# Language-model tower with a sorted expert stage: the last attention group written out with row and index tiles of its own

## The edit

The body of group 15 is no longer the common function: each engine has its own written-out order for it, in which the gate of group 14 stands earlier, the second pair's transposes and products follow more closely, and some results go to other PSUM banks, so that fewer of them share one. The last group has its own tiles `rows_last` and `slot_last`; ScalarE fills the rows, the destinations are written once at the start of the program, and the waits of the last group's index, weight and row writes on `rows_sent` are gone. The 67 unread matmuls before the expert stage become 50. In the first expert round three unread matmuls are replaced by the first two of the second step's four `up` products; the other two follow where all four stood. `own_sub` is the second half of the old `softmax` on VectorE, called at the same place in the common body.

```diff
...
+        def ends_at(g):
+
+            return isinstance(g, int) and g == NG - 1
+
+        def gate_bank(g):
+
+            return ps_tok if isinstance(g, int) and g >= NG - 2 else ps_g1
+
+        def z_bank(g, p):
+
+            return ps_scores if ends_at(g) and p == 1 else ps_z
+
+        def probs_bank(g, b):
+
+            return ps_g0 if ends_at(g) and b % 2 else ps_pt
...
+                src, at = (rows_last, slot_last) if ends_at(g) else (rows, slot_u)
                 if first == 0:
                     wait(pool, w_put, g + 1)
                     wait(pool, slotu_ready, g + 1)
-                    wait(pool, dest_next, g + 1)
+                    if ends_at(g):
+                        wait(pool, rows_filled, NG)
+                    else:
+                        wait(pool, dest_next, g + 1)
                     passed_by(pool)
                 for i in range(first, last):
                     b, k = i // 2, i % 2
                     pool.indirect_dma_start(
-                        sorted_rows, bass.IndirectOffsetOnAxis(ap=slot_u[:, k, b:b + 1], axis=0),
-                        rows[:, k, b, :], None).then_inc(rows_sent, 16)
+                        sorted_rows, bass.IndirectOffsetOnAxis(ap=at[:, k, b:b + 1], axis=0),
+                        src[:, k, b, :], None).then_inc(rows_sent, 16)
...
+            for par in range(2):
+                step(pool.iota(rows_last[par * HALF:(par + 1) * HALF, :, :, ROW - 1:ROW].bitcast(I32),
+                               pattern=[[NTOK, 2], [P, GB], [0, 1]], base=(NG - 1) * GB * P + par, channel_multiplier=2))
...
             body(NG - 1)
+            fill(NG - 2)
             route(NG - 2)
-            fill(NG - 2)
-            send(NG - 2, 0, 4)
-            send(NG - 2, 4, 8)
-            fill(NG - 1)
-            send(NG - 1, 0, 4)
-            send(NG - 1, 4, 8)
+            send(NG - 2, 0, 8)
+            send(NG - 1, 0, 8)
...
+            g = NG - 1
+            scores(g, 0)
+            values(g, 0)
+            diagonal(g)
+            values(g, 2)
+            project_out(g - 1, 1)
+            values(g, 1)
+            scores(g, 1)
+            gate_y(g - 1)
+            turn_probs(g, 0)
+            turn_probs(g, 1)
+            gate(g - 1)
+            attend(g, 0)
+            values(g, 3)
+            attend(g, 1)
+            turn_probs(g, 2)
+            own_key(g, 0)
+            turn_probs(g, 3)
+            attend(g, 2)
+            rank(g - 1)
+            turn_z(g, 0)
+            attend(g, 3)
+            own_key(g, 1)
+            project_out(g, 0)
+            turn_z(g, 1)
+            project_out(g, 1)
+            wait(pe, h2_ready[0], NG)
+            keep_streaming(ps_z[:, 0, :], 9)
+            gate_y(g)
+            keep_streaming(ps_z[:, 0, :], 2)
+            gate(g)
+            keep_streaming(ps_z[:, 0, :], 13)
+            rank(g)
...
-            keep_streaming(ps_scores[:, 0, :], 67)
+            keep_streaming(ps_z[:, 0, :], 50)
...
+            def up(i, q, experts, us=range(4)):
+                if 0 in us:
+                    wait(pe, *ago(xt_ready, i, q, 0))
+                    wait(pe, *ago(hid_ready, i, q, 2))
+                    passed_by(pe)
                 bank = (ps_scores, ps_z)[q % 2]
-                for u, e in enumerate(experts):
+                for u in us:
+                    e = experts[u]
                     for part in (ew12_high, ew12):
                         last = mm(bank[:, u // 2, u % 2 * 2 * HID:(u % 2 + 1) * 2 * HID],
                                   x_t[:, q % 2, u, :].bitcast(F32R),
                                   part[:, bass.ds(e * (2 * HID), 2 * HID)].bitcast(F32R),
                                   start=(u % 2 == 0 and part is ew12_high))
-                last.then_inc(up_psum[q % 2], 1)
...
+                    if first and q == 1:
+                        up(i, 1, experts[1], (2, 3))
+                    else:
+                        experts[q] = experts_of(i * QB + q)
+                        up(i, q, experts[q])
...
-                        keep_streaming(ps_tok[:], 3)
+                        experts[1] = experts_of(i * QB + 1)
+                        up(i, 1, experts[1], (0, 1))
                         down(i, 0, experts[0])
...
+            def fill_last():
+                wait(act, y2_ready, NG)
+                wait(act, pool_const, PADS_AT)
+                act.activation(rows_last[:, :, :, 0:D], y2[:].unsqueeze(1).broadcast_to([P, 2, GB, D]), ACT.Copy)\
+                   .then_inc(rows_filled, 1)
...
-                wait(dve, rows_sent, g * 128)
-                dve.tensor_copy(rows[:, :, :, D], wt[:]).then_inc(w_put, 1)
+                if not ends_at(g):
+                    wait(dve, rows_sent, g * 128)
+                dve.tensor_copy((rows_last if ends_at(g) else rows)[:, :, :, D], wt[:]).then_inc(w_put, 1)
...
-                wait(dve, rows_sent, g * 128)
-                dve.tensor_copy(slot_u[:], slot_f[:]).then_inc(slotu_ready, 1)
+                if not ends_at(g):
+                    wait(dve, rows_sent, g * 128)
+                dve.tensor_copy((slot_last if ends_at(g) else slot_u)[:], slot_f[:]).then_inc(slotu_ready, 1)
...
-            body(NG - 1)
-            add_attention(NG - 1, 1)
-            gate_stats(NG - 1)
-            gate_norm(NG - 1)
-            gate_logits(NG - 1)
-            split_weights(NG - 2)
-            gate_first(NG - 1)
-            gate_second(NG - 1)
-            slot_base(NG - 1)
-            slots(NG - 1)
-            weigh_picks(NG - 1)
-            split_weights(NG - 1)
+
+            g = NG - 1
+            row_maxima(g, 0)
+            add_attention(g - 1, 1)
+            softmax(g, 0)
+            gate_stats(g - 1)
+            own_sub(g, 0)
+            own_values(g, 0)
+            gate_norm(g - 1)
+            row_maxima(g, 1)
+            softmax(g, 1)
+            gate_logits(g - 1)
+            own_sub(g, 1)
+            gate_first(g - 1)
+            gate_second(g - 1)
+            denominators(g, 0)
+            normalize(g, 0)
+            own_values(g, 1)
+            weigh_picks(g - 1)
+            slot_base(g - 1)
+            slots(g - 1)
+            split_weights(g - 2)
+            denominators(g, 1)
+            normalize(g, 1)
+            add_attention(g, 0)
+            split_weights(g - 1)
+            add_attention(g, 1)
+            gate_stats(g)
+            gate_norm(g)
+            gate_logits(g)
+            gate_first(g)
+            gate_second(g)
+            weigh_picks(g)
+            slot_base(g)
+            slots(g)
...
+            split_weights(NG - 1)
...
```

More of the change, by code:

```diff
@@ L161, in lm_tower_kernel @@
         rows = sb("rows", [P, 2, GB, ROW])
+        rows_last = sb("rows_last", [P, 2, GB, ROW])
         y2 = sb("y2", [P, GB, D])
@@ L177, in lm_tower_kernel @@
         slot_u = sb("slot_u", [P, 2, GB], U32)
+        slot_last = sb("slot_last", [P, 2, GB], U32)
         dmx = sb("dmx", [P, GB])
@@ L302, in lm_tower_kernel @@
         N_EMBED, N_TOK, N_ATT = 16 * 6, 16 * 9, 16 * 16
-        ZEROS_AT, IDENT_AT, TOK_AT, ONES_AT, CAUSAL_AT, PC, PADS_AT = 1, 3, 7, 8, 13, 38, 47
+        ZEROS_AT, IDENT_AT, TOK_AT, ONES_AT, CAUSAL_AT, PC, PADS_AT = 1, 3, 7, 8, 13, 38, 49
         EMBED_AT, TABLE_AT, FILM_AT, W2_AT, QKV_T_AT, KEY_AT, QKV_W_AT, QKV_AT, WO_AT = 1, 10, 11, 19, 20, 21, 22, 24, 32
@@ L794, in turn_probs @@
                 wait(pe, p_ready[p], g + 1)
-                wait(pe, (diag_ready, pt_ready[0], pt_ready[1], zt_ready[0])[b], g + 1)
+                if ends_at(g):
+                    wait(pe, (diag_ready, v_ready[2], pt_ready[0], pt_ready[1])[b], g + 1)
+                else:
+                    wait(pe, (diag_ready, pt_ready[0], pt_ready[1], zt_ready[0])[b], g + 1)
+                bank = probs_bank(g, b)
                 for j in range(4):
                     c, at = j // 2, (2 * par + j % 2) * P
-                    last = pe.transpose(ps_pt[:, j * P:(j + 1) * P], probs[:, p, c, at:at + P], ident[:])
+                    last = pe.transpose(bank[:, j * P:(j + 1) * P], probs[:, p, c, at:at + P], ident[:])
                 last.then_inc(pt_psum, 1)
@@ L805, in attend @@
                 wait(pe, v_ready[b], g + 1)
-                wait(pe, h2_ready[1 - b // 2], g + b // 2)
+                if ends_at(g) and b >= 2:
+                    wait(pe, sub_ready[1], NG)
+                else:
+                    wait(pe, h2_ready[1 - b // 2], g + b // 2)
                 w = 2 * (DH + 1)
+                bank = z_bank(g, b // 2)
                 for j in range(4):
-                    last = mm(ps_z[:, par, j * w:(j + 1) * w], probs_t[:, par, j, :], v_odd[:, b, j, :, :],
+                    last = mm(bank[:, par, j * w:(j + 1) * w], probs_t[:, par, j, :], v_odd[:, b, j, :, :],
                               start=(j == 0), stop=False)
@@ L819, in own_key @@
                     at = slice(par * HALF, (par + 1) * HALF)
```

(86 more changed lines are left out.)

## The computation

```
h = token_layer(ids, mask, rel_dist)          # embeddings, neighbour sum, two small layers
h = h + attention(layernorm(h))               # 8 heads of 32; a token sees odd earlier tokens and itself
x = layernorm(h)
probs = softmax(x @ gate_w + gate_b)          # 16 experts
top_probs, top_idx = top_k(probs, 2); top_probs /= sum(top_probs)
out = h + sum_k top_probs[k] * (silu(x @ w1[e_k]) * (x @ w2[e_k])) @ w3[e_k]      # hidden 128
```

## Baseline

| | |
|---|---|
| median of 3 runs | 695.75 us (694.02 to 698.42) |
| profiled execution | 698.43 us, span 696.7 us |
| busy share of the span | TensorE 82%, VectorE 60%, GpSimd 55%, ScalarE 51% |
| mean granted TensorE clock | 0.934 of full speed |
| 450 to 460 us | TensorE busy 4.12 us of 10, granted clock 0.89 |
| 460 to 470 us | TensorE busy 8.15 us of 10, granted clock 0.77 |
| 470 to 480 us | TensorE busy 9.32 us of 10, granted clock 1.00 |
| the sixteen pad writes, issue on SyncE and ScalarE | from 460.8 us, 8.24 us and 7.77 us |
| GpSimd between the first and second send of group 14 | 3.07 us |

### Profiler output for the unedited kernel

The page is one execution under the profiler, slowest core; times in us unless marked ns, Lnnn a source line. Parts: engine busy times, 40 slices in busy tenths (PEclk is TensorE's granted clock), DMA queues, the critical chain, the costliest instruction groups (busy, mean ns, idle before and its releaser), DMA issues. The chain is left out here.

```text
span 696.7 us, 15606 instructions
## 1 busy us (share of the span) xinstructions
PE 573.9 (82%) x3962; PEld 445.8 (64%) x3963; DVE 416.8 (60%) x1133; ACT 353.5 (51%) x850; POOL 380.5 (55%) x485
## 2 busy tenths in 40 slices
PE   3879999899999999999998988769988888888700
PEld 2557777777767767777777766425677657667500
DVE  4654887877887787787787787521333334343305
ACT  1346775775786686676676676202433333343300
POOL 6521244744744654664574535360677777777750
PEclk9969999999999999999999999989978898998955
DMA  3920110210110220120120000022252222220019
GB/s 78 186 66 1 32 40 17 54 45 9 54 48 6 54 50 12 46 52 21 35 61 11 13 23 24 17 52 37 55 177 58 59 57 56 51 56 27 27 52 331
DMA packets 74755, 37.43 MB, mean 54 GB/s; under 512 B 54054, under 2 KB 66726, under 8 KB 74598
## 3 DMA queue, kind: packets, MB, share of 16 engines
q1 hardware_dynamic: 63382, 25.44, 16.2%
q0 software_dynamic: 8704, 9.06, 3.9%
q10 hardware_dynamic: 2640, 2.58, 1.1%
HBM read 22.73 MB, written 14.32 MB: 53 GB/s over the span
## 5 line engine op out<-in xcount | busy, mean ns | idle before, releaser
L612 POOL DMA_INDIRECT expert_out<-y_rows,ends x144 | 139.6, 969 | 65.4 <-issue 40.3
L568 POOL DMA_INDIRECT sorted_rows<-rows,slot_u x128 | 132.8, 1037 | 51.5 <-issue 40.4
L439 POOL TENSOR_TENSOR weighted<-rel_sb,adj_f 128x512 f32<-128x512 f32 x16 | 24.0, 1499 | 96.5 <-PE bank L670 96.4
L622 PE MATMUL ps_z<-v_odd,probs_t 128*128 128x66 f32 x512 | 64.8, 275 | 0.3 <-DVE resid L1606 0.2
L622 PEld LDWEIGHTS ps_z<-v_odd,probs_t 128*128 128x128 f32 x512 | 60.8, 191 | 2.1 <-issue 0.4
L1338 ACT ACTIVATE x_t<-bank 128x512 fp32r<-128x512 f32 x36 | 21.5, 598 | 64.6 <-PE bank L999 64.6
L1204 ACT ACTIVATE probs_t<-bank 128x512 f32<-128x512 f32 x64 | 38.2, 597 | 30.1 <-PE bank L799 28.9
L1187 ACT ACTIVATE v_odd<-bank 64x128 f32<-64x128 f32 x128 | 35.3, 276 | 28.6 <-PE bank L622 27.1
L622 PE MATMUL ps_scores<-causal,ident_b 128*128 128x512 bf16 x172 | 45.7, 395 | 3.4 <-DVE bo_rows L1418 1.9
L799 PE MATMUL bank<-ident,probs 128*128 128x128 f32 x256 | 40.2, 280 | 8.9 <-ACT probs_t L1204 7.9
L622 PE MATMUL bank<-ew_sb,probs 128*128 x288 | 45.2, 308 | 1.7 <-ACT probs L1344 1.2
(11 more groups left out here) (256 smaller groups left out, 1463.9 us busy)
## 6 DMA issues: line engine op xcount, KB each, us to landing
pads<-sorted_rows SPq DMA_DIRECT2D x142, 33.0 KB, 1.8
rel_sb<-_fside_BSS_rel_dist_dram SPq DMA_DIRECT2D x32, 128.0 KB
ids_sb<-in_x_dram SPq DMA_DIRECT2D x16, 200.0 KB
expert_out<-y_rows,ends POOLq DMA_INDIRECT x144, 2.2
ew<-in_L_ffn_w_dram SPq DMA_DIRECT2D x4, 512.0 KB, 10.2
sorted_rows<-rows,slot_u POOLq DMA_INDIRECT x128
out_dram<-resid SPq DMA_DIRECT2D x32, 64.0 KB
resid<-out_dram ACTq DMA_DIRECT2D x1, 2048.0 KB
```

Of the source, the lines that this page charges most:

```text
L439: pool.tensor_tensor(weighted[:].rearrange("p b (two t) -> p b two t", two=2), rel_sb[:].rearrange("p b (t two) -> p b two t", two=2), adj ...
L568: pool.indirect_dma_start(sorted_rows, bass.IndirectOffsetOnAxis(ap=slot_u[:, k, b:b + 1], axis=0), rows[:, k, b, :], None).then_inc(rows_ ...
L612: pool.indirect_dma_start(expert_out, bass.IndirectOffsetOnAxis(ap=ends[:, q, u, 1:2].bitcast(U32), axis=0), y_rows[:, q, u, :], None).the ...
L622: return pe.matmul(out, lhsT, rhs, start=start, stop=stop, skip_group_check=True)
```

## A guess before measuring

The prediction took one chain through group 15's index cast, sends and rows as the bound, not any engine's throughput. Its terms, 7.7 + 2.3 + 1, about 11 us, gave 685.0 us, range 681.5 to 689.5.

## Measured

The edit saved 1.4% of the run time.

The kernel after took 686.41 us (median of 4 runs, 685.93 to 686.61) against 695.84 us (4 runs, 694.02 to 698.42), a ratio of 0.9861 with a 95% interval of 0.9829 to 0.9893. Timed again on another occasion it took 687.93 us against 696.53 us, ratio 0.9866 (0.9850 to 0.9883). It is 1.3 to 1.4% faster, by 8.6 to 9.4 us. The profiled execution has a span of 684.5 us where before had 696.7.

What follows compares the result with a forecast made beforehand.

Steps and rivals of the forecast that it cites:

- The chain through the last group bounds this stretch: Between last attention and first expert products, one chain and no engine's throughput bounds; the index cast waits 4.79 us on shared tiles.
- The sends of group 14 come some 4 us earlier: Written-out body puts group 14's gate, ranks and slots some 4 us earlier, freeing GpSimd by about 452 us.
- The last group's own order gains 1.5 to 2 us, less 0.7 us: Group 15: tighter order of its second pair gains 1.5 to 2 us; weights now ahead of the slots cost 0.7 us.
- The split rows are there 7.7 us sooner: Group 15's sends start near 452.5 us, 7.5 us sooner; its split rows are there near 468 us instead of 475.75.
- the prediction's rival: Group 14's sends stay late, pad writes wait last, TensorE at half clock: about 698 us; no separate chance, within 1% 0.14.
- The 50 fillers no longer overshoot the rows, which saves 2.3 us: Before the expert stage, fifty fillers take 11.6 us instead of 15.56, ending shortly before the rows; saves 2.3 us of overshoot.
- Halving the second step's products saves about 1 us: In the first expert round, halving the second step's up products takes off about 1 us.
- The clock stays full: From last attention to first expert products, TensorE's clock should stay full as idle time before the table shrinks; no loss counted.

## Review

### Why the prediction was right, and where a step of it failed

The main cause of the gain is that the last group's sends of sorted rows begin 7.0 us sooner, counted from the first row maximum of that group (the anchor below): 29.5 us after it instead of 36.5 us. Two things make that. With the own row and index tiles alone the sends began 3.2 us sooner and the kernel took 690.82 us (before: 696.02 us). With the whole change except these tiles, so with the written-out body on the shared tiles, they began 4.3 us sooner and it took 689.78 us. Body and tiles together, without the two smaller parts (50 instead of 67 unread matmuls, called fillers here, and the halved up products), took 688.88 us against 696.53 us; the whole change took 687.93 us on that occasion and 686.41 us on the first.

Point by point:

- **The chain through the last group bounds this stretch.** Right. The cast of the indices had waited 4.79 us for the sends of the group before it, and that wait is gone; rows, transposes and first scatter all moved forward with the sends. What the wait consisted of also showed: the sends of a group end on GpSimd, and the semaphore comes 1.2 us after that, 2.20 us after the last one's start. The Trainium skill, "DMA: Bandwidth & Descriptors", section "Anatomy of one DMA — SWDGE (gpsimd) path", gives about 2.0 us of fixed cost for a DMA of GpSimd, most of it the confirmation that the write has landed. By that, the trace's 2.20 us agrees, while the last send of the last group took 3.3 us to land in the kernel after.
- **The sends of group 14 come some 4 us earlier.** Right: 15.9 us after the anchor instead of 20.4 us. The pause of about 3.07 us between the first two of them stayed in every kernel that was profiled, with either order of the body, and cost nothing after the change, because the last of them ended as the next group's indices were ready (448.82 us both).
- **The last group's own order gains 1.5 to 2 us, less 0.7 us.** Right. Its last residual sum came 1.7 us sooner (19.1 us after the anchor, before 20.7 us), and the path from there to the summed indices grew by 0.55 us.
- **The split rows are there 7.7 us sooner.** Mis-sized a little: 6.9 us (52.2 to 45.3 us from the anchor). Most of it is that the sends began 7.0 us sooner and not 7.5 us. Besides, the last send landed 3.3 us after its start, and the pad writes, which the prediction's rival had feared as the last wait, were done only 0.2 us before it. So sends that began still sooner, with the pad writes where they are, would have gained about 0.2 us here (an estimate from these two landings).
- **The 50 fillers no longer overshoot the rows, which saves 2.3 us.** Right in size, wrong in what did it: TensorE had turned to the rows 2.3 us after they were split, and now 0.15 us after. But the three kernels with the own tiles and 67 fillers show 0.1 to 0.3 us as well. There the 67 took 14.6 us and not 15.6 us, and they began 14.2 to 14.8 us before the rows were split instead of 13.2 us. The shorter run was not needed.
- **Halving the second step's products saves about 1 us.** Not settled. With whole products and 67 fillers the kernel took 688.88 us, with the whole change 687.93 us, which is within the noise and changes two things. What the traces show is that the second step's scatters followed the first's by 6.2 us instead of 7.8 us.
- **The clock stays full.** This step failed. TensorE's idle time before the table did shrink, from 6.48 us to 1.05 us, but the 50 fillers ended 3.0 us before the rows came. The transposes behind this idle time still took their 0.63 us; then eight up products took 2.17 us instead of 1.83 us, and the granted clock of the two 10 us windows from 460 us was 0.83, a mixture of full speed (2.4 GHz) and half (1.2 GHz). With 67 fillers the gap was gone and both windows showed 1.00. The Trainium skill, "TensorE: Matmul & The Clock Gate", section "HAM oscillation — how this bites in real kernels", says that gaps in which the engine idles for DMAs bring its clock back to half. By that, the trace agrees, as do the 67 fillers. The first scatter came 11.0 us after the first transposes instead of 9.0 us. With halved products and a full clock it was 9.3 us, so the clock makes 1.7 us of this loss and the halved products, two of which stand ahead of the first step's last products, 0.3 us. In two more executions with 50 fillers the clock cost 0.9 us and 1.5 us by the same reckoning. The sum had neither.

The gap of 3.0 us was partly in the prediction's own figures. It priced a filler at 0.23 us, taken from the 67 of the kernel before, which ran in part at a lower clock; at full clock 50 of them took 10.97 us and not 11.6 us, and the rows came 0.8 us later than it said.

The prediction added up 11 us off a median of 695.75 us, so 685.0 us, and 686.41 us was measured. In the profiled pair it reads: 9.0 us at the first transposes, less 2.0 us up to the first scatter, plus 1.9 us that the train of 144 scatters was shorter (185.1 us against 187.0 us), gives 8.9 us at the last scatter. That the total came so close is in part luck: a loss of 2.0 us that the prediction did not have was nearly made up by the train, shorter by 1.9 us where it had counted on 1 us. Another 3.4 us in that pair is no gain: the same program reached its last group at 420.1 us in one execution and at 423.8 us in another.

Why the loss of clock hardly shows at the end: GpSimd issues a scatter every 1.27 us (0.96 us busy and 0.30 us between two), so 143 such steps take 181 us of the 184 to 187 us from the first scatter to the last. TensorE's speed counts there only where a step's rows are late for the scatters, which was 8.1 us of waiting before and 5.5 us after. With 67 fillers and a full clock the kernel needed 240.4 us from the anchor to the last scatter, against 241.6 us and 240.1 us with 50 in two executions, and its median of 688.58 us was no better. Whether 50 or 67 is the better number stays open.

### What to carry to other kernels

When a buffer is shared between two rounds of DMAs, look at what stands right behind the wait before pricing its removal: here 4.8 us of waiting hid an engine that was busy until 1.3 us before the wait's end, and only an earlier predecessor and a buffer of its own together gave 7 us. Filler matmuls have to be counted anew when the thing they bridge moves, at the time that one takes at full clock (here 0.22 us and not 0.23 us), and a gap of 3 us at their end is enough to be seen in the granted clock. Before reading a few microseconds out of two traces, subtract the time at which both pass a point ahead of the change.

### What was not expected of the hardware

- The start of the program varies by some microseconds with unchanged code. In the two executions of the kernel after the first row maximum came at 39.3 us and at 41.7 us, and the last group was reached 3.6 us apart. The profiled kernels fell into a range from 420.1 to 423.8 us at that point, and the first pair of before and after stood near its two ends.
- The expert stage is paced by GpSimd's issue of indirect scatters, 1.27 us each, and not by TensorE: 181 us of the 184 to 187 us from the first scatter to the last.
- The last send of a group does not always land equally soon: 2.20 us after its start for group 14 in the kernel before, 3.2 to 4.2 us for group 15 in four executions with the own tiles and the written-out body. No run tells why.
- A pause of 3.06 to 3.09 us between the first and the second send of group 14 stood in the kernel before and in every variant, wherever these sends lay in time. No run tells what it is.
